# Expert weights loaded ahead of the expert stage into tiles of their own, with the expert loop unrolled

## What was changed

`ew` and `ewd` hold eleven experts in place of four. Step a of the tile pipeline, from tile 5 on, issues the two loads of one expert (0 to 10), 352 KB and 176 KB. The weights of the other five go into tiles that the pipeline has used for the last time (`wqkv`, `score_b`, `prob_b`, `prob_a`); their ten loads are issued by SyncE behind the last step but ahead of the loads of the experts' rows. No weight is loaded in the expert stage any more: the loads of `ew` by SyncE and of `ewd` by ScalarE in it are gone. The expert stage is written out for all engines, where the experts 8 to 15 were in a hardware loop whose waits take a register's value. The rope tables `cos_a` and `sin_a` shrink from 512 to 16 columns (256 KB to 8 KB each) and are repeated over the heads by VectorE's operand with a step of zero. The rest of the diff gives names to the PSUM banks (`bk_qk` and others) and leaves each use in the bank that it had; it is left out here.

```diff
 D_RING = 4
+RESIDENT = 11
 FJ = 2
...
-        cos_a = sb("cos_a", [P, 2 * CM])
-        sin_a = sb("sin_a", [P, 2 * CM])
+        cos_a = sb("cos_a", [P, HD])
+        sin_a = sb("sin_a", [P, HD])
...
-        ew = sb("ew", [P, D_RING, CC, 2 * EI])
-        ewd = sb("ewd", [P, D_RING, 2, CM])
+        ew = sb("ew", [P, RESIDENT, CC, 2 * EI])
+        ewd = sb("ewd", [P, RESIDENT, 2, CM])
...
-        wox_hi = ewd[:, :, :, :].rearrange("p a b o -> p (a b) o")
-
+        wox_hi = ewd[:, 0:H // 4, :, :].rearrange("p a b o -> p (a b) o")
+
+        def late(tile, n, count, cols):
+
+            flat = tile[:, :, :].rearrange("p a b -> p (a b)")
+            return [flat[:, n + k * 2 * cols:n + (k + 1) * 2 * cols].rearrange("p (c n) -> p c n", c=2)
+                    for k in range(count)]
+
+        ew_of = ([ew[:, e, :, :] for e in range(RESIDENT)] + late(wqkv, 0, 2, 2 * EI) + late(score_b, 0, 2, 2 * EI)
+                 + late(prob_b, 0, 1, 2 * EI))
+        ewd_of = ([ewd[:, e, :, :] for e in range(RESIDENT)] + late(prob_a, 0, 4, CM)
+                  + late(score_b, 2 * 2 * 2 * EI, 1, CM))
...
-        ew_in = [sem(f"ew_in{i}") for i in range(D_RING)]
-        ewd_in = [sem(f"ewd_in{i}") for i in range(D_RING)]
+        weights_in = sem("weights_in")
+        late_in = [sem(f"late_in{e}") for e in range(RESIDENT, E)]
...
-        def run_experts(step, eng):
-
-            for i in range(2):
-                for k in range(D_RING):
-                    step(i, k)
-            with eng.Fori(2, E // D_RING) as i:
-                for k in range(D_RING):
-                    step(i, k)
-            for k in range(3):
-                step(E // D_RING, k)
+        def run_experts(step):
+
+            for n in range(E + 3):
+                step(n // D_RING, n % D_RING)
...
-            def load_expert(i, k):
-                e = D_RING * i + k
-                at(eng, d_gu_psum, e - D_RING + 1 if not isinstance(i, int) or i else 0)
-                eng.dma_start(ew[:, k, :, :], io["ew"][bass.ds(e, 1), :, :].rearrange(
-                    "e (c p) n -> p (e c) n", p=P)).then_inc(ew_in[k], 16)
+            def load_gate_up(dst, e, s):
+                eng.dma_start(dst, io["ew"][bass.ds(e, 1), :, :].rearrange("e (c p) n -> p (e c) n", p=P)).then_inc(s, 16)
+
+            def load_down(dst, e, s):
+                eng.dma_start(dst[0:EI // 2], io["ewd"][bass.ds(e, 1), :, :].rearrange("e (c p) n -> p (e c) n", c=2))\
+                   .then_inc(s, 16)
+
+            def load_resident(e):
+                load_gate_up(ew[:, bass.ds(e, 1), :, :].rearrange("p e c n -> p (e c) n"), e, weights_in)
+                load_down(ewd[:, bass.ds(e, 1), :, :].rearrange("p e c n -> p (e c) n"), e, weights_in)
+
+            def load_late():
+
+                eng.wait_ge(a_qkv, TILES)
+                for e in range(RESIDENT, RESIDENT + 2):
+                    load_gate_up(ew_of[e], e, late_in[e - RESIDENT])
+                eng.wait_ge(a_av, TILES)
+                for e in range(RESIDENT, RESIDENT + 4):
+                    load_down(ewd_of[e], e, late_in[e - RESIDENT])
+                eng.wait_ge(b_prob, 4 * TILES)
+                for e in range(RESIDENT + 2, RESIDENT + 4):
+                    load_gate_up(ew_of[e], e, late_in[e - RESIDENT])
+                load_down(ewd_of[E - 1], E - 1, late_in[E - 1 - RESIDENT])
+                eng.wait_ge(b_pT_psum, 4 * TILES)
+                load_gate_up(ew_of[E - 1], E - 1, late_in[E - 1 - RESIDENT])
...
-            def load_first_experts():
-                eng.wait_ge(wvo_sb, 4)
-                for k in range(D_RING):
-                    load_expert(0, k)
-
             def step(a, b, c, d, e):
                 if isinstance(e, int) and e == 0:
-                    load_first_experts()
+                    eng.wait_ge(wvo_sb, 4)
                 if a is not None:
                     if not (isinstance(a, int) and a == 0):
                         load_xT(a)
+                    if not isinstance(a, int) or a >= TILES - RESIDENT:
+                        load_resident(a - (TILES - RESIDENT))
...
+            load_late()
             eng.wait_ge(c_sent, 16 * TOPK * TILES)
             for k in range(D_RING):
                 load_slots(0, k)
             store_shared(TILES - 1)
-            with eng.Fori(1, E // D_RING) as i:
+            for i in range(1, E // D_RING):
                 for k in range(D_RING):
                     load_slots(i, k)
-                    load_expert(i, k)
...
-                    eng.wait_ge(ew_in[s], 16 * (i + 1 if k >= 1 else i))
+                    if e == 0:
+                        eng.wait_ge(weights_in, 16 * 2 * RESIDENT)
+                    if e >= RESIDENT:
+                        eng.wait_ge(late_in[e - RESIDENT], 16 * 2)
                     eng.wait_ge(d_xT, e + 1)
                     at(eng, d_mid, two_ago(e, i, 1 - k))
                     for c in range(CC):
-                        mm = eng.matmul(bank[2 + s % 2][:, 0:2 * EI], exT[:, s % 2, c, :], ew[:, s, c, :],
+                        mm = eng.matmul(bank[2 + s % 2][:, 0:2 * EI], exT[:, s % 2, c, :], ew_of[e][:, c, :],
...
-                    eng.wait_ge(ewd_in[s], 16 * (i + 1 if k >= 3 else i))
...
-                        mm = eng.matmul(bank[6 + s % 2][:, 0:CM], e_midT[:, s % 2, c, :], ewd[0:EI // 2, s, c, :],
+                        mm = eng.matmul(bank[6 + s % 2][:, 0:CM], e_midT[:, s % 2, c, :], ewd_of[e][0:EI // 2, c, :],
...
-            def load_down(i, k):
-                e = D_RING * i + k
-                if not isinstance(i, int) or i:
-                    eng.wait_ge(d_down, e - D_RING + 1)
-                eng.dma_start(ewd[0:EI // 2, k, :, :], io["ewd"][bass.ds(e, 1), :, :].rearrange(
-                    "e (c p) n -> p (e c) n", c=2)).then_inc(ewd_in[k], 16)
-
             def expert(i, k):
                 if have(i, k, 0):
-                    load_down(i, k)
...
-                pairs = "p (i two) -> p i two"
-                eng.tensor_tensor(qk_cos[:, :], SA[0][:, :], cos_a[:, :], ALU.mult)
-                src = SA[0][:, :].rearrange(pairs, two=2)
-                dst = qk_sin[:, :].rearrange(pairs, two=2)
-                tab = sin_a[:, :].rearrange(pairs, two=2)
-                eng.tensor_tensor(dst[:, :, 0:1], src[:, :, 1:2], tab[:, :, 0:1], ALU.mult)
-                then(eng.tensor_tensor(dst[:, :, 1:2], src[:, :, 0:1], tab[:, :, 1:2], ALU.mult))
+                heads, pairs = "p (h d) -> p h d", "p (h i two) -> p h i two"
+                eng.tensor_tensor(qk_cos[:, :].rearrange(heads, d=HD), bk_qk[:, :].rearrange(heads, d=HD),
+                                  cos_a[:, None, :].to_broadcast([P, 2 * H, HD]), ALU.mult)
+                src = bk_qk[:, :].rearrange(pairs, i=HD // 2, two=2)
+                dst = qk_sin[:, :].rearrange(pairs, i=HD // 2, two=2)
+                tab = sin_a[:, :].rearrange("p (i two) -> p i two", two=2)
+                halves = [P, 2 * H, HD // 2]
+                eng.tensor_tensor(dst[:, :, :, 0], src[:, :, :, 1],
+                                  tab[:, :, 0][:, None, :].to_broadcast(halves), ALU.mult)
+                then(eng.tensor_tensor(dst[:, :, :, 1], src[:, :, :, 0],
+                                       tab[:, :, 1][:, None, :].to_broadcast(halves), ALU.mult))
```

More of the change, by code:

```diff
@@ L210, in layer @@
         bank = [ctx.enter_context(nc.psum_tensor(f"bank{i}", [P, 512], F32)) for i in range(8)]
-        SA, SB, SC = bank[0:4], bank[4:7], bank[7]
+        bk_wvo = bank[7]
+        bk_qk = bank[0]
+        bk_v = bank[1]
+        bk_av = bank[0]
+        bk_raw = bank[2]
+        bk_at = bank[3]
+        bk_ao = bank[1]
+        bk_in = bank[6]
+        bk_lat = bank[4]
+        bk_bo = bank[4]
+        bk_ct = bank[7]
+        bk_rout = bank[7]
+        bk_rank = bank[7]
+        bk_mt = bank[7]
+        bk_co = bank[7]
+        bk_wqk = [bank[4], bank[5]]
+        bk_tr = [bank[2], bank[3]]
+        bk_sa = [bank[0], bank[1], bank[2], bank[3]]
+        bk_q = [[bank[5], bank[6], bank[4]], [bank[5], bank[6], bank[4]]]
+        bk_sb = [bank[5], bank[6], bank[4], bank[5]]
+        bk_pt = [bank[4], bank[5], bank[6], bank[4]]
+        bk_bv = [bank[5], bank[6]]
+        bk_up = [bank[7], bank[7]]
         const_a_in, const_in = sem("const_a_in"), sem("const_in")
@@ L506, in a_project @@
                 for c in range(CC):
-                    mm = eng.matmul(SA[0][:, :], xT[:, c, :], wqkv[:, c, 0:2 * CM], start=c == 0, stop=c == CC - 1)
+                    mm = eng.matmul(bk_qk[:, :], xT[:, c, :], wqkv[:, c, 0:2 * CM], start=c == 0, stop=c == CC - 1)
                 mm.then_inc(a_qk_psum, 1)
@@ L532, in a_scores @@
                     rows = slice(VW * j, VW * j + VW)
-                    mm = eng.matmul(SA[j][:, P * g:P * g + P], kT[rows, g, :], qT[rows, g, :],
+                    mm = eng.matmul(bk_sa[j][:, P * g:P * g + P], kT[rows, g, :], qT[rows, g, :],
                                     start=True, stop=True)
```

(32 more changed lines are left out.)

94 lines of the change are left out of this document (47 added, 47 removed).

## The program it belongs to

```python
def reference(x, ctx_2048, itok, ...):
    x = _layernorm(x + attn(x, W_qkv, W_o))                       # 16 heads of 16, causal, rope, q and k RMS-normed
    x = _layernorm(x + xattn(x, ctx_2048, itok, W_kvc, W_dq, ...))  # latent cross attention, window of 8 keys
    x = _layernorm(x + ffn(x, gate_w, w_gate, w_up, w_down, ...))
    return x

def ffn(hidden_states, gate_w, w_gate, w_up, w_down, sw_gate, sw_up, sw_down):
    E, K, I, CAP = 16, 4, 176, 128
    x = hidden_states.reshape(-1, h)                              # 2048 tokens of 256
    scores = softmax(x @ gate_w.T)
    topk_w, topk_i = top_k(scores, K);  topk_w = topk_w / (topk_w.sum(-1) + 1e-20)
    # each expert takes its first CAP tokens: buf[e, slot] is the token, wbuf[e, slot] its weight
    ...
    xg = xpad[buf]                                                # (16, 128, 256)
    mid = silu(einsum('ech,ehi->eci', xg, w_gate)) * einsum('ech,ehi->eci', xg, w_up)
    eout = einsum('eci,eih->ech', mid, w_down) * wbuf[..., None]
    y = zeros((T + 1, h)).at[buf.reshape(-1)].add(eout.reshape(-1, h))[:T]
    return y + (silu(x @ sw_gate) * (x @ sw_up)) @ sw_down
```

## Baseline

| | us |
|---|---|
| time, median of 3 runs (lowest to highest) | 663.88 (660.31 to 666.55) |
| the profiled execution's own time | 661.5 |
| its span | 659.7 |
| TensorE busy (share of the span) | 574.9 (87%) |
| VectorE busy | 432.1 (65%) |
| ScalarE busy | 350.7 (53%) |
| GpSimd busy | 317.0 (48%) |

### One profiled run, no edit

The page is one execution under the profiler, slowest core; times in us unless marked ns, Lnnn a source line. Parts: engine busy times, 40 slices in busy tenths (PEclk is TensorE's granted clock), DMA queues, the critical chain, the costliest instruction groups (busy, mean ns, idle before and its releaser), DMA issues.

```text
span 659.7 us, 14440 instructions
## 1 busy us (share of the span) xinstructions
PE 574.9 (87%) x4256; PEld 445.7 (68%) x4256; DVE 432.1 (65%) x1581; ACT 350.7 (53%) x1111; POOL 317.0 (48%) x390
## 2 busy tenths in 40 slices
PE   5579999999999999999999999999999985798500
PEld 3357778787878686878787878787878764455300
DVE  2037686868687878787878787877777583143334
ACT  1227484847474757565666656575757371232113
POOL 2343636463737373736464645455554222234534
PEclk9589999999999999999999999999999899699955
DMA  9960301110101010101000101010000000299574
GB/s 263 280 146 7 104 10 46 31 51 26 54 16 44 16 33 16 30 16 27 16 24 16 32 11 37 8 32 21 19 16 17 9 9 17 83 271 244 104 209 189
DMA packets 51085, 42.90 MB, mean 65 GB/s; under 512 B 15366, under 2 KB 46578, under 8 KB 50960
## 3 DMA queue, kind: packets, MB, share of 16 engines
q1 hardware_dynamic: 41248, 34.46, 17.9%
q0 software_dynamic: 5376, 4.36, 3.6%
q10 hardware_dynamic: 4432, 3.72, 1.8%
HBM read 29.38 MB, written 19.83 MB: 75 GB/s over the span
## 4 chain that ended last, share of the span: by engine, by line
PE 70%; DMA 9%; DVE 8%; SPq 5%; issue 5%; POOL 2%; ACT 1%; DVEq 0%; POOLq 0%; ACTq 0%
PE bank L602 12%; PE bank L502 10%; PE bank L642 9%; PE bank L616 8%; PE bank L669 6%; DMA y_dram<-e_out,etok 6%; PE bank L633 5%; PE bank L507 4%; PE bank L533 3%; PE bank L542 2%; PE bank L563 2%; DVE score_b L1177 2%; PE bank L512 2%; DVE qq_o L1166 2%; PE bank L586 2%
## 5 line engine op out<-in xcount | busy, mean ns | idle before, releaser
L917 ACT ACTIVATE prob_b<-score_b,negmax_b 128x128 f32<-128x128 f32 x256 | 99.2, 390 | 6.0 <-DVE negmax_b L1177 5.6
L1383 POOL TENSOR_TENSOR qk_rs<-qk_ms,minus_half 128x16 f32<-128x16 f32 x32 | 94.5, 2954 | 2.7
L1380 POOL TENSOR_SCALAR qk_ms<-qk_ss 128x16 f32<-128x16 f32 x32 | 6.4, 201 | 153.5 <-DVE qk_ss L1089 152.2
L1443 POOL DMA_INDIRECT slots_dram<-row,slot_no x64 | 65.8, 1028 | 23.3 <-issue 19.0
L1177 DVE CUSTOM_DVE_ANT_0 score_b<-bank,mask_b 128x128 f32<-128x128 f32 x256 | 58.9, 284 | 17.0 <-PE bank L616 17.0
L602 PE MATMUL bank<-qcT,wqr 96*128 96x128 f32 x512 | 68.2, 281 | 0.4 <-ACT qcT L897 0.4
L602 PEld LDWEIGHTS bank<-qcT,wqr 96*128 96x128 f32 x512 | 60.8, 191 | 4.2 <-ACT qcT L897 0.5
L642 PE MATMUL bank<-wvo,att_bT 128*128 128x256 f32 x256 | 62.0, 386 | 0.0
L642 PEld LDWEIGHTS bank<-wvo,att_bT 128*128 128x128 f32 x256 | 47.3, 190 | 21.2 <-ACT att_bT L930 13.0
L616 PE MATMUL bank<-kk_e,qq_e 128*128 128x128 f32 x256 | 52.5, 286 | 6.9 <-DVE qq_o L1166 6.9
L616 PE MATMUL bank<-kk_o,qq_o 128*128 128x128 f32 x256 | 49.5, 275 | 0.0
(11 more groups left out here) (167 smaller groups left out, 1344.1 us busy)
## 6 DMA issues: line engine op xcount, KB each, us to landing
ew<-in_ew SPq DMA_DIRECT2D x16, 352.0 KB, 4.8
ewd<-in_ewd ACTq DMA_DIRECT2D x16, 176.0 KB
slots_dram<-ex SPq DMA_DIRECT2D x16, 136.5 KB, 3.5
ex<-slots_dram SPq DMA_DIRECT2D x16, 136.5 KB, 3.7
xT<-in_xT SPq DMA_DIRECT2D x16, 128.0 KB, 2.1
x_in<-in_x SPq DMA_DIRECT2D x16, 128.0 KB, 2.0
ctxT<-in_ctxT SPq DMA_DIRECT2D x16, 128.0 KB, 2.2
y_dram<-row SPq DMA_DIRECT2D x16, 128.0 KB, 1.9
```

The costliest lines, as they stand in the source:

```text
L917: ins = eng.activation(prob_b[:, h, :], score_b[:, h, :], ACT.Exp, bias=negmax_b[:, h:h + 1], scale=-1.0, accum_out=den_b[:, h:h + 1])
L1383: eng.tensor_tensor(out, eps_tile, minus_half[:, 0:n], ALU.pow).then_inc(done_s, 1)
L1443: eng.indirect_dma_start(out=slots_dram[:, :], out_offset=bass.IndirectOffsetOnAxis(ap=slot_no[:, k:k + 1], axis=0), in_=row[:, :], in_off ...
```

## Measured

Run time went up by 1.7%.

The changed kernel took 675.24 us (median of 4 runs, 673.27 to 676.5) where the kernel before took 664.45 us (median of 4, 660.31 to 666.55): 1.0167 times as long, 95% interval 1.0112 to 1.0223. So it is about 11 us slower, where 9.4 us faster was forecast. The profiled execution has a span of 673.9 us, 14.2 us over that of before.

What follows compares the result with a forecast made beforehand. The prediction took the expert stage as bound by its additions to HBM. Its terms summed as 663.9 - 8.3 - 1.2 + 0.5 = 654.9 us, put at 654.5 us, range 649 to 661.

Steps and rivals of the forecast that it cites:

- Hidden, since the DMA share is 0.07: Tile loop: 528 KB more a step costs nothing, as DMA share is 0.07 while TensorE is busy 233.94 of 240 us.
- strongest way to slower: Tile loop: TensorE waits for input and context loads behind 528 KB, 2 us in eleven steps, 22 us, 677 us; slower 0.05.
- The gain of the expert stage: Expert stage, second addition to last: with no weights in flight, links shorten, 37.2 us for 45.5 us, 8.3 us less.
- Unrolling: Expert stage written out: takes little, a tenth or two of the five us in a link.
- The gain at the start: Kernel start, DMA full for 33 us: tables bring 0.5 MB less, up to 1.8 us, counted as 1.2 us less.
- The ten late loads: Beside the last tile's sends: five late experts' 2.6 MB take some 10 us, may delay the experts' first rows, 0.5 us more.
- The rope with repeated tables: VectorE's rope: should cost the same with repeated tables.

## Afterwards

### Why the prediction was wrong

The prediction was 654.5 us, 9.4 us faster; measured was 1.0167 times the time of before, some 11 us slower. The spans of the profiled executions differ by 14.2 us: +2.8 up to the projection of tile 3, +16.7 in the eleven steps of the loop from the projection of tile 4 to that of tile 15, +2.5 from there to the second addition to HBM, -7.4 from that to the last addition, and -0.4 in the rest.

**The main cause is the place of the loads in SyncE's queue, not their bytes.** In each loop step, 528 KB of expert weights are issued ahead of the 0.5 KB of segment numbers. The segment numbers come about 2.5 us later. GpSimd stands waiting for them (39.2 us in eleven steps where it was 9.7) with its sends and its masking of `prob_a` queued behind. TensorE then waits 11.9 us for that masking, where it never waited for it, and the eleven steps take 16.7 us more. With the same loads issued behind the segment and input loads, the kernel took 654.34 us, 0.9839 of the time before (0.9757 to 0.9921). With the loads alone added to the old kernel, ahead of the segment load, it was 1.0255 times as long (1.0135 to 1.0374). With the loads left ahead but GpSimd's sends put before its wait, the kernel took 649.19 us, 0.9752 of the time before (0.9669 to 0.9836). The Trainium skill, "DMA: Bandwidth & Descriptors", section "Two DMAs through the same engine are not ordered", says that descriptors of one queue in one DMA engine start in order. The trace agrees with that as far as it shows it: behind the 528 KB the segment load landed in 3.3 us (median) where it took 2.0.

**"Hidden, since the DMA share is 0.07" is the step that failed.** The prediction put the loads in the loop at no cost; they cost 16.7 us. The mean share told that the bytes have room, and that held: the share rose to only 0.12. It told nothing of a small transfer issued right behind the large ones. The rows that decide this are GpSimd's wait for the segment load, up to 1.2 us in every step already before, so that it had no slack, and the masking that starts right behind GpSimd's last send. The prediction's strongest way to slower named a delay of small loads behind the 528 KB, 2 us a step and 22 us in all. That was near the truth with the wrong transfers, the input and the context instead of the segment numbers, and it was given a chance of 0.05. The input `x`, issued behind the segment numbers, landed late too (2.9 us where it was 2.0), but no engine waited for it. A load that is known to be waited for just behind the new ones deserved a look at its own wait before it was called hidden.

**A collision on the way.** With GpSimd's wait 2.7 us longer in the mean step (29.5 us in eleven), the masking met, in three of eleven steps, VectorE's sum into `qq_o`, which took 3.13 to 3.19 us in place of 0.69 us; TensorE stood 2.1 us each time (6.4 us in all). In the old kernel it met the sum into `qq_e` in each step, 1.40 us in place of 0.69 us (TensorE's waits: 4.7 us). So this part is a net 1.7 us in TensorE's waits by the rows; with the wait for `prob_a` it makes 13.6 of the 16.7 us. The Trainium skill, "SBUF — State Buffer", section "Who interferes with whom", says that a VectorE instruction with two inputs in SBUF contends with a GpSimd instruction that reads SBUF, and that the ports the two share are an exclusive lock. The trace agrees: the sum has both inputs in SBUF, the masking reads and writes `prob_a` there, and the sum ended 0.6 us behind the last of four masking instructions.

**The other 3.1 us are TensorE's own busy time, at a lower clock.** It was busy for 351.72 us in the eleven steps where it was 348.58, for the same 2752 matmuls. In three steps the granted clock fell to 0.50, which is 1.2 GHz, right behind a wait of TensorE of 1.9 to 2.1 us; the mean of these steps was 0.95, and TensorE was busy for 33.1 to 33.4 us in each, against 31.5 to 31.7 us in the eight steps at 1.00. Three other waits of 1.9 or 2.2 us had no such fall behind them. With the loads reordered, the waits and the low stretches were both gone (348.63 busy us), so this too came with the delay. The prediction had no term for it.

**The gain of the expert stage was right.** Forecast: 8.3 us less from the second addition to the last (37.2 for 45.5 us). Measured: 7.4 us less (38.2 us), and 7.7 us less in the kernel with the loads reordered (37.9 us). The eight additions of the chain took 3.7 to 4.5 us, where five of the eight had taken 4.7 to 6.1 us, when the weights no longer filled the DMA engines (share 0.65 where it was 1.00). Unrolling was called little, and it was: with the stage only written out, the time was 0.9989 of before (0.9952 to 1.0026).

**The gain at the start, 1.2 us, came and was lost again.** The first projection of all began at 6.92 us before and at 5.96 us in the changed kernel; in the four kernels with small tables it was 5.9 to 6.6 us, in the four with the old ones 6.9 to 7.3 us. But the projection of tile 3 began at 91.94 us before and at 94.78, 92.02, 91.19 and 92.98 us in the four kernels with small tables. In three runs with the old tables and other edits it was 93.5 to 94.0 us. So at that point the kernels with one kind of tables lie 2 to 4 us apart, and the gain of 1 us is within that. The changed kernel was 1.1 us ahead at the projection of tile 1 (33.73 for 34.82 us) and 2.8 us behind at that of tile 2 (66.53 for 63.71). The loss lies in matmuls at the lower clock, which begin in these windows (length, busy us of PE, PEld, DVE, ACT and POOL, granted clock, DMA share, GB/s; before, then after):

```profile
45.00:49.00 4.00, 4.00 (x23) 3.31 (x22) 1.24 (x4) 1.73 (x6) 0.62 (x1) 0.74 0.20 46
```

After:

```profile
45.00:49.00 4.00, 4.00 (x15) 3.09 (x13) 0.31 (x1) 1.19 (x4) 0.00 (x0) 0.50 0.12 33
```

At a granted clock of 0.50, which is 1.2 GHz, TensorE did 15 matmuls in 4 us where it did 23 at 0.74, and in the next 4 us 21 at 0.54 where it did 43 at 1.00. In both, TensorE had stood idle for most of the 4 us before (busy 1.51 and 1.25 us from 41 to 45). The loads of the loop had not begun then, so this is not their doing.

**The ten late loads were put at 0.5 us, and their cost is open.** Beside them the last of the last but one tile's sends to the experts' slots landed in 5.05 us where it was 1.49 us, and the stretch from this send to the next matmul for the shared expert was 6.61 us where it was 4.61. But with the late loads moved away it took the same 6.61 us, at a low clock. Moved to just behind the first experts' rows they cost 11 us more, since the fifth expert's rows then took 8.53 us to come, behind 2.6 MB.

The rope with repeated tables cost nothing, as forecast: its product with `cos_a` takes 683 ns where it took 684 ns.

### What to carry to other kernels

A prefetch that fits the idle share of the DMA engines can still cost time for each load issued right behind it: put bulk loads last in their step, behind every small load that an engine waits for, and look up that engine's own wait first. When an in-order engine waits for a transfer, ask what stands behind the wait in its program; work that does not need the data, as the sends and the masking here, can go ahead of the wait. Here 528 KB a step cost 16.7 us in one place and nothing two loads further down.

### What the runs showed of the hardware

A sum of VectorE over two SBUF tensors (64 x 512, float32), recorded from 0.12 us before GpSimd's run of four masking instructions, took 3.13 us and ended 0.6 us behind the last of the four, as if it had waited for all of them and not for one. The same sum, issued 1.56 us into such a run, took 1.40 us and also ended 0.6 us behind it. Moving the masking away from VectorE's sums, by GpSimd's order alone, made the old kernel 0.9883 times as long (0.9809 to 0.9957).

A wait of TensorE of some 2 us can cost more than itself. Behind three of six waits of 1.9 to 2.2 us the granted clock fell to 0.50 for a stretch, and the step had 1.4 to 1.9 us more of busy time for the same matmuls; behind the other three it stayed at 1.00.
